# Projections as three one-pass products of split operands in six of eight chunk steps

### What is the reference?

```python
b, T, _ = x.shape            # x = layernorm(input), (2, 1024, 256)
q = x @ Wq                   # 256 -> 128
k = x @ Wk * scaling         # 256 -> 128
gk = log_sigmoid(x @ Wkg1 @ Wkg2 + bkg2) / NORM_GK   # 256 -> 128
v = x @ Wv                   # 256 -> 256
g = x @ Wg + bg              # 256 -> 256
# per chunk of 128 tokens and head:
gkc = cumsum(gk)
A = tril((q * exp(gkc)) @ (k * exp(-gkc)).T)
o = A @ v + (q * exp(gkc)) @ S
S = exp(gkc[-1])[:, None] * S + (k * exp(gkc[-1] - gkc)).T @ v
# o is normalised per head
y = x_in + (silu(g) * o) @ Wo
out = y + experts(layernorm(y))
```

### What does the change do?

A projection for chunk 2 to 7 (steps 1 to 6) is made of three products of split operands. ScalarE writes the turned x as its high part (fp32r), and VectorE subtracts it from PSUM for the low part; the five weights are split once, three between steps -1 and 0, two between steps 0 and 1. The splits of expert 0's matrices that stood there go between steps 1 and 2 and ahead of step 5, which is taken out of the ACT and DVE loops. VectorE's separate minimum of the gate is folded into the gate argument. For SBUF space, four buffers of the expert stage lie in `masked`.

```diff
-        gact = [sb(f"gact{h}", [P, 2 * B]) for h in range(2)]; hid = [sb(f"hid{h}", [P, 2 * B]) for h in range(2)]
+        gact = [masked[:, 0, h * 2 * B:(h + 1) * 2 * B] for h in range(2)]; hid = [masked[:, 1, h * 2 * B:(h + 1) * 2 * B] for h in range(2)]
...
+        def split_from(n):
+            return not (isinstance(n, int) and n < 1)
...
                 def turn_x():
                     e.wait_ge(S["xnT_ps"], nxt + 1)
-                    e.activation(xnT[:].rearrange("p k n -> p (k n)"), pX[:], ACT.Copy).then_inc(S["xnT_d"], 1)
+                    if split_from(n):
+                        e.activation(xnT_hi[:].rearrange("p k n -> p (k n)"), pX[:], ACT.Copy).then_inc(S["xnT_hi_d"], 1)
+                    else:
+                        e.activation(xnT[:].rearrange("p k n -> p (k n)"), pX[:], ACT.Copy).then_inc(S["xnT_d"], 1)
...
             input_scale(2, stat_parts[2])
+            def weight_hi(dst, src, done):
+                e.activation(flat_of(dst), flat_of(src), ACT.Copy).then_inc(S[done], 1)
+            e.wait_ge(S["wkg_d"], 1)
+            weight_hi(wkg_hi, wkg, "wkg_hi_d")
...
+            weight_hi(wk_hi, wk, "wk_hi_d")
+            act_step(0, True, True, False, scale=(3, stat_parts[3]))
...
+            weight_hi(wg_hi, wg, "wg_hi_d")
...
+            weight_hi(wv_hi, wv, "wv_hi_d")
+            act_step(1, True, True, True, scale=(4, stat_parts[4]))
             split_hi(0, 0, 0)
-            act_step(0, True, True, False, scale=(3, stat_parts[3]))
+            with e.Fori(2, NCH - 3) as n:
+                act_step(n, True, True, True)
             split_hi(0, 0, 1)
-            act_step(1, True, True, True, scale=(4, stat_parts[4]))
-            with e.Fori(2, NCH - 2) as n:
-                act_step(n, True, True, True)
+            act_step(NCH - 3, True, True, True)
...
                 def gate_argument():
-                    e.wait_ge(S["gate_low_d"], n + 1)
                     e.wait_ge(S["gate_log_d"], n + 1)
-                    e.tensor_tensor(sigm[:], gate_low[:], gate_log[:], ALU.subtract).then_inc(S["gate_arg_d"], 1)
+                    e.scalar_tensor_tensor(sigm[:], gate[:], 0.0, gate_log[:], ALU.min, ALU.subtract).then_inc(S["gate_arg_d"], 1)
+
+                def split_x():
+                    e.wait_ge(S["xnT_hi_d"], n)
+                    e.tensor_tensor(flat_of(xnT_lo), pX[:], flat_of(xnT_hi).bitcast(F32), ALU.subtract).then_inc(S["xnT_lo_d"], 1)
...
                 if attend:
                     update_state()
+                if split_from(n):
+                    split_x()
+                if attend:
                     mask(0)
...
-                gate_lower()
...
+            def proj3(dst, lhs_hi, lhs_lo, rhs_hi, rhs_lo):
+                for k in range(KD):
+                    e.matmul(dst, lhs_hi(k), rhs_hi(k), start=(k == 0), stop=False)
+                    e.matmul(dst, lhs_hi(k), rhs_lo(k), start=False, stop=False)
+                    last = e.matmul(dst, lhs_lo(k), rhs_hi(k), start=False, stop=(k == KD - 1))
+                return last
...
+                def from_x(dst, w, w_hi, w_lo, cols=slice(0, HALF)):
+                    if split_from(n):
+                        return proj3(dst, lambda k: w_hi[:, k, cols], lambda k: w_lo[:, k, cols], lambda k: xnT_hi[:, k, :], lambda k: xnT_lo[:, k, :])
+                    return proj(dst, lambda k: w[:, k, cols], lambda k: xnT[:, k, :])
...
                 def project_z():
-                    e.wait_ge(S["xnT_d"], nxt + 1)
+                    if split_from(n):
+                        e.wait_ge(S["xnT_lo_d"], n)
+                        if isinstance(n, int):
+                            e.wait_ge(S["wv_lo_d"], 1)
+                    else:
+                        e.wait_ge(S["xnT_d"], nxt + 1)
```

More of the change, by code:

```diff
@@ L68, in gla_moe_layer @@
         wkg1T = sb("wkg1T", [R, D]); wkg2 = sb("wkg2", [R, HALF]); wkg = sb("wkg", [P, KD, HALF])
+        wkg_hi = sb("wkg_hi", [P, KD, HALF], F32R); wkg_lo = sb("wkg_lo", [P, KD, HALF], F32R)
+        wq_hi = sb("wq_hi", [P, KD, HALF], F32R); wq_lo = sb("wq_lo", [P, KD, HALF], F32R)
+        wk_hi = sb("wk_hi", [P, KD, HALF], F32R); wk_lo = sb("wk_lo", [P, KD, HALF], F32R)
+        wg_hi = sb("wg_hi", [P, KD, D], F32R); wg_lo = sb("wg_lo", [P, KD, D], F32R)
+        wv_hi = sb("wv_hi", [P, KD, D], F32R); wv_lo = sb("wv_lo", [P, KD, D], F32R)
         bias_k = sb("bias_k", [P, 1]); bias_g = sb("bias_g", [P, KD])
@@ L77, in gla_moe_layer @@
         eps_col = sb("eps_col", [P, 1])
-        xn = sb("xn", [P, NB, D]); xnT = sb("xnT", [P, KD, NB * P])
+        xn = sb("xn", [P, NB, D]); xnT = sb("xnT", [P, KD, NB * P]); xnT_hi = sb("xnT_hi", [P, KD, NB * P], F32R); xnT_lo = sb("xnT_lo", [P, KD, NB * P], F32R)
         z_low = sb("z_low", [P, NB * P]); z_log = sb("z_log", [P, NB * P]); decay_sum = sb("decay_sum", [P, NB, P])
@@ L82, in gla_moe_layer @@
         v = sb("v", [P, NB, D])
-        gate = sb("gate", [P, KD, NB * P]); gate_log = sb("gate_log", [P, KD, NB * P]); gate_low = sb("gate_low", [P, KD, NB * P]); sigm = sb("sigm", [P, KD, NB * P]); gate_silu = sb("gate_silu", [P, KD, NB * P])
+        gate = sb("gate", [P, KD, NB * P]); gate_log = sb("gate_log", [P, KD, NB * P]); sigm = sb("sigm", [P, KD, NB * P]); gate_silu = sb("gate_silu", [P, KD, NB * P])
         masked = sb("masked", [P, NB, H * P])
@@ L132, in gla_moe_layer @@
             "stats_d mean_var_d log_var_d rstd_d xn_d "
-            "wkg_ps wkg_d head_means_d wv_d "
-            "xnT_ps xnT_d z_ps z_abs_d z_exp_d z_log_d z_low_d decay_sum_d decay_q_d decay_k_d "
+            "wkg_ps wkg_d head_means_d wv_d wkg_hi_d wkg_lo_d wq_hi_d wq_lo_d wk_hi_d wk_lo_d wg_hi_d wg_lo_d wv_hi_d wv_lo_d "
+            "xnT_ps xnT_d xnT_hi_d xnT_lo_d z_ps z_abs_d z_exp_d z_log_d z_low_d decay_sum_d decay_q_d decay_k_d "
             "qk_ps q_pair_d k_inv_d k_endT_d k_end_ps k_end_d v_ps v_d "
-            "g_ps_d gate_d gate_abs_d gate_exp_d gate_log_d gate_low_d gate_arg_d sigm_d gate_silu_d "
+            "g_ps_d gate_d gate_abs_d gate_exp_d gate_log_d gate_arg_d sigm_d gate_silu_d "
             "scores_half_ps scores_ps masked_d inter_ps out_ps update_ps state_d state_wide_d "
@@ L173, in count @@
             return isinstance(value, int) and value <= 0
+        def split_from(n):
+            return not (isinstance(n, int) and n < 1)
+        flat_of = lambda w: w[:].rearrange("p k n -> p (k n)")
         stat_parts = (slice(0, 1), slice(1, 2), slice(2, 4), slice(4, 6), slice(6, NCH))
@@ L500, in _ @@
             input_scale(2, stat_parts[2])
+            def weight_hi(dst, src, done):
+                e.activation(flat_of(dst), flat_of(src), ACT.Copy).then_inc(S[done], 1)
+            e.wait_ge(S["wkg_d"], 1)
+            weight_hi(wkg_hi, wkg, "wkg_hi_d")
+            e.wait_ge(S["w_q"], 16)
+            weight_hi(wq_hi, wq, "wq_hi_d")
+            e.wait_ge(S["w_k"], 16)
+            weight_hi(wk_hi, wk, "wk_hi_d")
+            act_step(0, True, True, False, scale=(3, stat_parts[3]))
+            e.wait_ge(S["w_g"], 16)
+            weight_hi(wg_hi, wg, "wg_hi_d")
+            e.wait_ge(S["wv_d"], 1)
+            weight_hi(wv_hi, wv, "wv_hi_d")
+            act_step(1, True, True, True, scale=(4, stat_parts[4]))
             split_hi(0, 0, 0)
-            act_step(0, True, True, False, scale=(3, stat_parts[3]))
+            with e.Fori(2, NCH - 3) as n:
+                act_step(n, True, True, True)
             split_hi(0, 0, 1)
-            act_step(1, True, True, True, scale=(4, stat_parts[4]))
-            with e.Fori(2, NCH - 2) as n:
-                act_step(n, True, True, True)
+            act_step(NCH - 3, True, True, True)
             act_step(NCH - 2, True, True, True, route=True)
@@ L762, in decay @@
                         e.tensor_scalar(k_endT[:, b, :], k_inv[:, b, :], decay_q[:, b, P - 1:P], None, ALU.mult).then_inc(S["k_endT_d"], 1)
-                def gate_lower():
-                    e.wait_ge(S["gate_d"], KD * nxt + KD)
-                    e.tensor_scalar(gate_low[:], gate[:], 0.0, None, ALU.min).then_inc(S["gate_low_d"], 1)
                 def gate_out():
@@ L847, in _, with weight_lo @@
             input_stats(stat_parts[2])
-            split_lo(0, 0, 0)
+            def weight_lo(dst, src, hi, hi_done, done):
+                e.wait_ge(S[hi_done], 1)
+                e.tensor_tensor(flat_of(dst), flat_of(src), flat_of(hi).bitcast(F32), ALU.subtract).then_inc(S[done], 1)
+            weight_lo(wkg_lo, wkg, wkg_hi, "wkg_hi_d", "wkg_lo_d")
+            weight_lo(wq_lo, wq, wq_hi, "wq_hi_d", "wq_lo_d")
+            weight_lo(wk_lo, wk, wk_hi, "wk_hi_d", "wk_lo_d")
             e.wait_ge(S["rstd_d"], 3)
             vec_step(0, True, True, False, ahead=True, look=stat_parts[3])
-            split_lo(0, 0, 1)
+            weight_lo(wg_lo, wg, wg_hi, "wg_hi_d", "wg_lo_d")
+            weight_lo(wv_lo, wv, wv_hi, "wv_hi_d", "wv_lo_d")
```

(19 more changed lines are left out.)

### What does the profiler show before the change?

One profiled execution on the slowest core, in us unless ns is written; L12 is line 12 of the kernel. 1 busy time (PEld: TensorE's weight loads), 2 busy tenths in 40 slices (PEclk: granted clock), 3 DMA queues, 4 the chain that ended last, 5 costly groups with the idle time before them and its releaser, 6 DMA issues.

```text
span 423.1 us, 9161 instructions
## 1 busy us (share of the span) xinstructions
PE 393.5 (93%) x3209; PEld 352.6 (83%) x3210; DVE 270.5 (64%) x602; ACT 205.0 (48%) x431; POOL 151.2 (36%) x137
## 2 busy tenths in 40 slices
PE   7989999999998787699999999999999999999970
PEld 6866777777776587699999999999999999999970
DVE  3697786686778766476675684775575684574330
ACT  1558657656665340254544554643543654543430
POOL 4000000000002102326555564566466554665553
PEclk9999999999999979899999999999999999999996
DMA  6700010110100025116428237265227346243331
GB/s 185 279 1 27 25 51 8 42 50 0 50 29 21 26 81 165 51 41 162 101 45 214 43 76 203 45 162 101 39 43 212 55 82 182 48 61 56 57 63 29
DMA packets 29196, 33.92 MB, mean 80 GB/s; under 512 B 5926, under 2 KB 23280, under 8 KB 29168
## 3 DMA queue, kind: packets, MB, share of 16 engines
q0 software_dynamic: 9888, 13.39, 18.3%
q1 hardware_dynamic: 17296, 19.08, 13.4%
q10 hardware_dynamic: 1984, 1.08, 0.9%
HBM read 23.33 MB, written 10.95 MB: 81 GB/s over the span
## 4 chain that ended last, share of the span: by engine, by line
PE 82%; DVE 7%; ACT 3%; issue 3%; DMA 2%; POOL 1%; POOLq 1%; DVEq 0%; ACTq 0%
PE pS L1262 7%; PE pQG L1014 7%; PE pS L1263 6%; PE pS L1264 6%; PE pVY L1014 6%; PE pVY L1297 5%; PE pQG L1262 5%; PE pQG L1263 5%; PE pQG L1264 5%; PE pVY L1299 5%; PE pVY L1298 5%; PE pS L1053 4%; PE pZ L1014 3%; PE pX L1284 3%; PE pO L1116 2%
## 5 line engine op out<-in xcount | busy, mean ns | idle before, releaser
L316 POOL DMA_INDIRECT out_dram<-ybuf,idx_s x50 | 84.2, 1684 | 63.3 <-ACT ybuf L536 51.3
L304 POOL DMA_INDIRECT xg<-token_rows,idx_g x56 | 57.9, 1035 | 72.0 <-issue 36.2
L1262 PE MATMUL pS<-xhi,whi 128*128 128x256 f32 x200 | 59.5, 298 | 2.3 <-DVE xlo L931 1.7
L1297 PE MATMUL pVY<-whi,hhi 128*128 128x256 f32 x200 | 59.1, 296 | 0.6 <-DVE hlo L956 0.6
L1263 PE MATMUL pS<-xlo,whi 128*128 128x256 f32 x200 | 57.0, 285 | 0.0
L1264 PE MATMUL pS<-xhi,wlo 128*128 128x256 f32 x200 | 56.7, 284 | 0.0
L1262 PE MATMUL pQG<-xhi,whi 128*128 128x256 f32 x200 | 56.4, 282 | 0.0
L1263 PE MATMUL pQG<-xlo,whi 128*128 128x256 f32 x200 | 56.3, 282 | 0.0
L1299 PE MATMUL pVY<-whi,hlo 128*128 128x256 f32 x200 | 56.3, 282 | 0.0
L1298 PE MATMUL pVY<-wlo,hhi 128*128 128x256 f32 x200 | 56.3, 281 | 0.0
L1264 PE MATMUL pQG<-xhi,wlo 128*128 128x256 f32 x200 | 56.1, 280 | 0.0
(11 more groups left out here) (186 smaller groups left out, 826.0 us busy)
## 6 DMA issues: line engine op xcount, KB each, us to landing
raw<-in_L_ffn_gate_w_dram SPq DMA_DIRECT2D x8, 512.0 KB, 3.9
raw<-in_L_ffn_up_w_dram SPq DMA_DIRECT2D x8, 512.0 KB, 5.1
raw<-in_L_ffn_down_w_dram SPq DMA_DIRECT2D x8, 512.0 KB, 6.1
out_dram<-x SPq DMA_DIRECT2D x7, 256.0 KB, 2.1
token_rows<-x2n SPq DMA_DIRECT2D x7, 256.0 KB, 2.2
xs<-in_L_attn_x_dram SPq DMA_DIRECT2D x2, 768.0 KB, 7.6
xg<-token_rows,idx_g POOLq DMA_INDIRECT x56, 2.9
out_dram<-ybuf,idx_s POOLq DMA_INDIRECT x50, 3.8
```

What stands on the lines that cost most here:

```text
L304: e.indirect_dma_start(out=xg[:, u, :], out_offset=None, in_=rows[:, :], in_offset=bass.IndirectOffsetOnAxis(ap=idx_g[:, u:u + 1], axis=0) ...
L316: e.indirect_dma_start(out=sums[:, :], out_offset=bass.IndirectOffsetOnAxis(ap=idx_s[:, u:u + 1], axis=0), in_=ybuf[:, u * D:(u + 1) * D], ...
L1262: e.matmul(out_c, whi[q][:, w], xhi[:, x], start=(k == 0), stop=False)
L1297: e.matmul(y, hhi[h][:, x], whi[q][:, w], start=opens, stop=False, skip_group_check=True)
```

### How fast was the old version?

| what | value |
|---|---|
| time, median of 3 | 426.47 us (426.42 to 428.88) |
| the profiled execution: its time, its span | 424.82 us, 423.1 us |
| PE busy | 393.5 us (93%) |
| DVE busy | 270.5 us (64%) |
| ACT busy | 205.0 us (48%) |
| chain that ended last, PE's share | 82% |
| loop step from 84.0 to 100.5 us: PE, DVE, ACT busy | 16.50, 11.68, 10.27 us of 16.50 us |
| granted TensorE clock in that step | 1.00 |
| VectorE pass, 128x512 float32 (L728, L770) | 0.69 us |
| VectorE gate_low (L766), 128x512 | 0.43 us |
| split of one expert matrix, 128x1024: ACT, DVE | 1.04, 1.22 us |

### Faster or slower?

New time over old: 0.9871, so faster.

The changed kernel takes 421.37 us (median of 4, 421.18 to 422.32) beside 426.45 us for the kernel before (424.67 to 428.88): a ratio of 0.9871, with a 95% interval of 0.9829 to 0.9913. By the medians it is 5.1 us faster, by the ratio 1.3%. The profiled execution of the changed kernel took 421.31 us, its span is 419.5 us; the spans differ by 3.6 us.

The account below looks back on a forecast made before the run. The prediction took TensorE's gapless matmuls to bound the six changed steps. Saving 1.4 us a step, 8.6 us in six, less 1.1 us of added costs gave 7.5 us: 419.0 us expected, between 416.8 and 422.8 us.

Parts of the forecast that it names:

- The split of x: VectorE, behind the state update: one 0.69 us pass less a dropped 0.43 us, ending 0.7 us before the z projection starts.
- 42 products at 0.119 us: Projections of a step on TensorE: one-pass products at the expert stage's pace should take 5.0 us, saving 1.4 us a step.
- all 6.43 us of the old pieces: Five projection pieces of TensorE's chain in a step, 0.86 + 0.86 + 1.06 + 1.92 + 1.73 us, taken as 14 float32 products.
- Step 1 was to gain 1.4 us and lose 0.5: Step 1: 1.4 us saved as in each step, less 0.5 us of waiting as the last weight split lies ahead.
- the 0.3 us each for the expert splits moved to steps 2 and 5: Steps 2 and 5: the expert splits moved there were to cost about 0.3 us each.
- The opposite outcome that was named: VectorE and ScalarE become the limit: 1.4 us new waiting in each of six steps, about 427 us; within 1% had chance 0.17.

### Why was the prediction nearly right, and where it was not?

It said 419.0 us, between 416.8 and 422.8, faster by over 1% with a chance of 0.79. The time is 421.37 us, faster by 1.3% (0.9 to 1.7%). The cause was named rightly: TensorE sets the pace, one-pass products come every 0.119 us (measured: 12 of them in 1.42 us), and three of them are shorter than one float32 product. The split of x was right as well: with the splitting alone and plain products the loop step stayed at 16.48 us. The size of the gain was not right: 7.5 us were forecast, and the traces show 3.7 us in the steps that were changed, half of it. That the time still lies in the range is partly luck: its upper end was only 3.7 us under the 426.47 us of the kernel before, and the medians differ by 5.1 us, 1.4 us more than these steps account for. Three steps of the sum failed.

**42 products at 0.119 us were set against all 6.43 us of the old pieces.** This is the largest miss. The 6.43 us held about 0.4 us that are not float32 products: k (1.06 us beside 0.86 for z and q) and the gate (1.92 beside 1.73 for v, each of four float32 products) come right behind products that use 32 rows or 32 columns, and start 0.2 us dearer. This stays with one-pass products: k takes 0.91 us, and took 0.71 us once it was moved away from the products of 32 rows. For the gate it is inferred, from 1.61 us beside 1.43 for v. So a float32 product costs 0.43 us (1.73 / 4), three one-pass ones 0.36 us, and 14 x 0.076 us = 1.06 us a step is the gain, not 1.4 us. The Trainium skill, page "TensorEngine Tiling (Array Packing)", section "Key Properties", says that a change of the tiling mode drains TensorE; by that rule k and the gate pay at the change whatever their type is, and the trace agrees, with 0.2 us in the old and in the new kernel. Over six steps this is 2.2 us.

**The variance product was left out of the sum, as if it could start whenever v is done.** It writes the PSUM tile out of which ScalarE copies x2nT, the turned second norm, and so has to wait for that copy, which stands behind the two gate copies. In the kernel before, that copy ended at 98.08 us in one step and the variance product began at 98.35 us, right behind v: the copy came just in time. Now v is done earlier and the copy is not, and the piece grew from 0.86 to 1.10 us. With x2nT copied ahead of the gate it was 0.86 us again. This is 0.24 us a step, 1.2 us in steps 2 to 6, and with the first item it leaves 0.82 us a step.

**Step 1 was to gain 1.4 us and lose 0.5.** It lost 0.45 us in all. Its second mask was already only 0.2 us away from holding TensorE up in the kernel before, since VectorE's row holds the statistics of two more chunks besides a weight split. The split of x comes on top and brings the mask 0.56 us later, and what the products save up to there turns into a wait of 0.96 us for it. With plain products and no split of x in this step alone it took 16.48 us instead of 16.93; with the split and plain products it took 16.97. This item is 1.0 us. I added up VectorE's passes only as far as the z projection, where the wait came out at 0.24 us, and not to the second mask, where the step is decided.

The other way went the 0.3 us each for the expert splits moved to steps 2 and 5: steps 2 and 5 are 15.65 us long like those between them, so they cost nothing. Added up: 7.5 - 2.2 - 1.2 - 1.0 + 0.6 = 3.7 us. The opposite outcome that was named, 1.4 us of new waiting in every step, did not come: new waiting is 0.24 us in steps 2 to 6, and only step 1 gave all of its gain back.

The cause of the measured outcome, then: 14 float32 products a step at 0.43 us became 14 x 3 at 0.119 us, which shortened steps 2 to 6 by 0.82 us each and left step 1 0.45 us longer. That is 3.7 us in the traces. With the same splitting and plain products the kernel took 426.01 us, 4.6 us more than the changed one. The two profiled spans differ by 3.6 us; why the medians differ by 5.1 us is open.

### What carries over to other kernels?

Before the price of a product is taken from a piece of the chain, compare equal pieces with different neighbours (here k beside q, and the gate beside v): what differs belongs to the neighbour and stays when the product gets cheaper. When a busy engine is relieved, look at everything it waits for, the operands that others make and the tiles that others must have read before it overwrites them, and at how long each had been ready; slack under the expected gain becomes a wait. Add up the other engines' rows in the step that has the most extra work, as an average step doesn't show it.

### What did the runs show of the hardware?

The clock took back a gain that had been won. With ScalarE's x2nT copy put ahead of its gate copies, step 7 began its variance product 1.36 us sooner (135.57 instead of 136.93 us), after an idle time of TensorE of the same length (1.16 and 1.17 us), but at a granted clock that fell to 0.68 and 0.50, while it stayed at 1.00 in the changed kernel; the last output projection began at nearly the same time, 141.09 and 141.03 us. The kernel with the k projection put ahead of the score pair shows the same fall, 0.62 and 0.53 between 137 and 141 us, with a variance piece of 2.05 us. What the engine had done before was the same work in the same order in the first two, so I can't say from these runs what decided it. The same level shows at the start of the experts, where one-pass products come every 0.21 us for a while instead of 0.119, for 3.3 us in the kernel before and 5.0 us in the changed one. That is 23 products at the slow distance instead of 15, about 0.8 us.
